# A burst of idle products in the load phase, and one burst's second group finished in two halves, in a fused GroupNorm, MLP and Fourier filter block on 8 cores

**Profile.** How to read it: one execution, slowest core, us unless ns; L and a number is a source line. 1 busy time by engine, 2 the same in 40 slices (tenths; PEclk the granted TensorE clock), 3 DMA queues, 4 the chain that set the end, 5 groups by cost and what they waited for, 6 DMA issues and landing times.

```text
span 299.1 us, 5047 instructions; the slowest of 8 cores (296.4 to 299.1 us)
## 1 busy us (share of the span) xinstructions
PE 249.5 (83%) x2048; PEld 127.6 (43%) x2048; DVE 195.5 (65%) x264; ACT 162.6 (54%) x187; POOL 99.0 (33%) x86
## 2 busy tenths in 40 slices
PE   0200058799999999999999999999999999999990
PEld 0000057665445554555445444444445545244460
DVE  0697987786645574556525577887797555588481
ACT  1300004485568655775565777776668556587730
POOL 0100000164123321332122355566667213445441
PEclk9999999999999999999999999999999999999997
DMA  7999999910000000000000068889888899865537
GB/s 198 318 347 340 351 335 320 315 50 1 2 0 0 2 0 2 0 0 2 1 2 0 7 205 262 251 267 285 261 261 260 209 295 321 303 233 213 213 121 267
DMA packets 13991, 51.00 MB, mean 171 GB/s; under 512 B 1552, under 2 KB 2064, under 8 KB 12048
## 3 DMA queue, kind: packets, MB, share of 16 engines
q1 hardware_dynamic: 13536, 50.06, 51.3%
q10 hardware_dynamic: 432, 0.62, 0.6%
HBM read 33.89 MB, written 16.78 MB: 169 GB/s over the span
## 4 chain that ended last, share of the span: by engine, by line
PE 74%; DMA 18%; DVE 3%; ACT 1%; issue 1%; SPq 0%; DVEq 0%
PE slots L715 38%; DMA image<-x 18%; PE slots L689 12%; PE slots L694 10%; PE slots L699 10%; PE slots L740 5%; DVE image L588 1%; ACT hid L427 1%; DVE stats L604 1%; SPq L325 0%; DVE sums L569 0%; DVE xl L551 0%; DVE image L578 0%; DVEq L151 0%; PE slots L767 0%
## 5 line engine op out<-in xcount | busy, mean ns | idle before, releaser
L427 ACT ACTIVATE hid<-slots,small 128x1024 f32<-128x1024 f32 x128 | 131.5, 1121 | 58.4 <-PE slots L699 58.4
L715 PE MATMUL slots<-hid,small 128*64 128x512 f32 x512 | 118.6, 600 | 0.0
L557 DVE STREAM_TRANSPOSE image<-slots 128x512 f32<-128x512 f32 x63 | 66.8, 1060 | 72.0 <-PE slots L715 72.0
L406 POOL TENSOR_SCALAR xh<-image,nmean 128x512 fp32r<-128x512 f32 x61 | 59.3, 977 | 90.9 <-PE slots L699 88.4
L551 DVE SCALAR_TENSOR_TENSOR xl<-image,nmean,xh 128x512 fp32r<-128x512 f32 x64 | 64.0, 1044 | 0.8 <-POOL xh L406 0.7
L715 PEld LDWEIGHTS slots<-hid,small 128*64 128x64 f32 x512 | 33.5, 136 | 69.7 <-issue 46.8
L689 PE MATMUL slots<-xh,w1h 64*128 64x512 f32 x256 | 53.5, 414 | 0.0
L694 PE MATMUL slots<-xh,w1l 64*128 64x512 f32 x256 | 50.4, 389 | 0.0
L699 PE MATMUL slots<-xl,w1h 64*128 64x512 f32 x256 | 50.3, 388 | 0.0
L604 DVE BATCH_NORM_STATS2 stats<-image 128x6 f32<-128x512 f32 x59 | 36.5, 681 | 15.0 <-DMA image<-x 14.9
L780 PE MATMUL slots<-wconv 128*128 128x128 f32 x110 | 18.0, 321 | 31.9 <-DVE stats L604 31.0
(11 more groups left out here) (41 smaller groups left out, 49.2 us busy)
## 6 DMA issues: line engine op xcount, KB each, us to landing
image<-x SPq DMA_DIRECT2D x15, 1024.0 KB, 12.2
sums<-xo SPq DMA_DIRECT2D x16, 512.0 KB, 6.5
out<-sums SPq DMA_DIRECT2D x16, 512.0 KB, 5.4
image<-xo SPq DMA_DIRECT2D x12, 384.0 KB, 11.4
out<-image SPq DMA_DIRECT2D x12, 384.0 KB, 3.2
image<-xo SPq DMA_DIRECT2D x4, 512.0 KB, 12.5
sums<-xo SPq DMA_DIRECT2D x4, 384.0 KB, 5.5
out<-sums SPq DMA_DIRECT2D x4, 384.0 KB, 4.2
```

What stands on the lines that cost most here:

```text
L406: nc.gpsimd.tensor_scalar(xh[:, c % RING_X], image[:, c], nmean[:], 1.0, ALU.add, ALU.mult).then_inc(high_ready, 1)
L427: nc.scalar.activation(hid_of(u), h_of(u), ACT.Gelu, bias=b1[:, u % SETS:u % SETS + 1]).then_inc(gelu_done, 1)
L557: V.transpose(turned(c), y_of(c)).then_inc(transposed, 1)
L715: last = T.matmul(y[i * C:(i + 1) * C], w2[:, m], hid_of(u)[:, i], start=m == 0, stop=m == SETS - 1)
```

**Old kernel.**

| | before |
|---|---|
| timed runs, median (lowest to highest) | 300.62 us (300.33 to 300.84) |
| profiled execution, its own time | 300.95 us |
| span of the slowest core in it (core 2) | 299.1 us |
| spans of the eight cores | 296.4 to 299.1 us |
| mean granted TensorE clock of the cores | 0.991 to 0.997 |
| TensorE busy (matmuls) | 249.5 us, 83% of the span |
| VectorE, ScalarE, GpSimd busy | 195.5, 162.6, 99.0 us |
| bytes moved, core 2 | 51.00 MB, mean 171 GB/s |

**Task.**

```python
def _L0_conv_ref(x, w1, b1, w2, b2, cweight):      # P = 4
    h = jnp.einsum('bchw,oc->bohw', x, w1) + b1[None, :, None, None]
    h = jax.nn.gelu(h, approximate=False)
    y = jnp.einsum('bchw,oc->bohw', h, w2) + b2[None, :, None, None]
    b, c, H, W = y.shape
    y = y.reshape(b, c, H // P, P, W // P, P).transpose(0, 2, 4, 3, 5, 1)
    yf = jnp.fft.rfft2(y.astype(jnp.float32), axes=(3, 4), norm='ortho')
    yf = yf * (cweight[..., 0] + 1j * cweight[..., 1])
    y = jnp.fft.irfft2(yf, s=(P, P), axes=(3, 4), norm='ortho')
    return y.transpose(0, 5, 1, 3, 2, 4).reshape(b, c, H, W)

def _gn(v, G=32, eps=1e-5):
    g = v.reshape(B_, G, C_ // G, H_, W_)
    m, s = mean and variance of g over (2, 3, 4)
    return ((g - m) / jnp.sqrt(s + eps)).reshape(v.shape)

x = x + _L0_conv_ref(_gn(x), w1, b1, w2, b2, cweight)
```

**Change tried.** Three things. First, 24 idle products are put on TensorE right behind the wait for the taps, ahead of the paced ones. Second, in the last burst ScalarE signals after each half of its copy of the second group (group 27), GpSimd adds half by half, and SyncE stores half by half. Third, the counts in waits that come behind these signals are raised by one.

```diff
+IDLE_EARLY = 24
...
+COPIES_DONE = IN_BURSTS // NI - 1 + CH
...
             if done in COPIED_STEPS:
-                return z_copied, IN_BURSTS // NI + COPIED_STEPS.index(done) + 1
+                return z_copied, COPIES_DONE + COPIED_STEPS.index(done) + 1
...
@@ sync
                 if n < IN_BURSTS and n % NI:
                     sp.wait_ge(copy_added, n // NI + 1)
                 else:
                     sp.wait_ge(z_added, added(n))
+                if n == IN_BURSTS - 1:
+                    for ch in range(CH):
+                        sp.wait_ge(copy_added, IN_BURSTS // NI + ch)
+                        sp.dma_start(used(out[:, n], n)[:, ch], sum_of(n)[:, ch]).then_inc(x_out[n % SUMS], 16)
+                    continue
                 sp.dma_start(used(out[:, n], n), sum_of(n)).then_inc(x_out[n % SUMS], 16)
...
-                stores = sum(n % SUMS == k for n in [*range(FIRST_LAST), *(of[0] for of in STEPS_OF)])
+                stores = sum(n % SUMS == k for n in [*range(FIRST_LAST), *[IN_BURSTS - 1] * (CH - 1),
+                                                   *(of[0] for of in STEPS_OF)])
...
@@ gpsimd, add_copy
                 pool.wait_ge(*landed(n))
+                if n == IN_BURSTS - 1:
+                    for ch in range(CH):
+                        pool.wait_ge(z_copied, k + 1 + ch)
+                        part = sum_of(n)[:, ch]
+                        nc.gpsimd.tensor_tensor(part, copy_of(k)[:, ch, 0:width(n)], part,
+                                                ALU.add).then_inc(copy_added, 1)
+                    return
                 pool.wait_ge(z_copied, k + 1)
...
@@ scalar, copy_burst
+                    if k == IN_BURSTS // NI - 1 and ch < CH - 1:
+                        last.then_inc(z_copied, 1)
                 last.then_inc(z_copied, 1)
...
-                act.wait_ge(copy_added, IN_BURSTS // NI + k)
+                act.wait_ge(copy_added, COPIES_DONE + k)
...
@@ tensor
                 if done == 2:
-                    pe.wait_ge(z_copied, IN_BURSTS // NI)
+                    pe.wait_ge(z_copied, COPIES_DONE)
...
             pe.wait_ge(wconv_ready, 1)
+            idle(IDLE_EARLY)
             for n, c in enumerate(COUNTED):
```

**After the run.** The kernel needs nearly the same time, 0.45% more.

The changed kernel is slower: 302.02 us against 300.38 us, ratio 1.0045 with a 95% interval of 1.0032 to 1.0058. The forecast was 300.3 us, within 299.6 to 301.2 us. One of the six executions after, at 335.97 us, was a slow one (four cores at a granted clock of 0.82 to 0.90); it is left out of the ratio, as such executions are in all ratios here, though not of the median.

What follows compares the result with a forecast made beforehand. TensorE was taken to bound the middle and the stores the end; minus 0.2 us at the head of the steps, minus 0.1 us in the queue and nothing for the idle products took 300.62 to 300.3 us, within 299.6 to 301.2 us.

Steps and rivals of the forecast that it cites:

- I expect almost nothing from the idle products: On TensorE ahead of the paced products: the 24 idle products fit into a gap and add nothing to the sum.
- the gap: On TensorE, from the taps written by 13.77 us to the first paced product at 40.53 us: 26.8 us.
- the estimated 11 us: Length of the 24 idle products at two records each and 0.23 us per record, ending near 25 us.
- The halves: minus 0.3 us: In group 27's copy, add and store: GpSimd starts some 0.5 us earlier; the gains are minus 0.2 and minus 0.1 us.
- 0.2 us at the head of the steps: At the first step stores behind group 27: they gain 0.1 to 0.2 us at most, counted as minus 0.2 us.
- 0.1 us in the queue: In the queue of seven step stores over 6.73 us: less crowding, counted as minus 0.1 us.
- The strongest way to the other side: In the store queue: the extra issue delays later ones by about 0.7 us, giving 301.3 us; slower by over 0.2%: 0.18.
- The bytes of group 27 were gone: Before the closing stores: DMA engines nearly empty from 290 to 292 us, so moving 384 KB forward shortens them little.
- The clock: At mm1 on TensorE: it starts at 60.34 us in any case, since it waits for the statistics; no change counted.

**Why the prediction was wrong.**

**The main cause.** The 24 idle products cost the time, although they run in a gap of 27 us. They lengthen TensorE's instruction stream by 96 product and weight-load records. In the kernel before, 16 blocks of 16 KB bring that stream, and the last one begins 1.4 to 2.5 us behind the first product of the steps. With the products, the sixteenth comes 2.3 to 2.6 us ahead of it, and a seventeenth 3.6 to 5.5 us behind it, from half a microsecond before TensorE's last product to 1.4 us behind it (its steps take 4.10 us). By then the last stores keep all 16 DMA engines busy at some 385 GB/s. Most engines are then done sooner (the mean rate falls below 150 GB/s 8.7 us behind the first product, and 9.3 us before), but a rest goes on at 25 GB/s, the rate of one engine, for 1.1 to 2.6 us (0.3 to 1.5 us before), and the kernel ends when the last store has landed. The 24 products alone gave a ratio of 1.0051; 24 products of 4 columns, 1.34 us of work, gave 1.0043; 16 such products gave 1.0038 with 17 transfers, and 8 gave 0.9992 with 16. So it is shown that the longer stream costs the time, and that the loss comes with the late block. That this block sits on the very engine that ends last is argued, from the rate and from its place: the later it begins, the longer the rest (1.3 us in the mean where it begins before 4.4 us, 2.4 us behind 5.1 us, over 32 cores).

The Trainium skill, in "Runtime: NRT & Kernel Launch", section "Instruction fetch mechanics", has the instructions brought in blocks of 16 KiB, 256 instructions each, through a DMA queue of the sequencer. By that, the traces agree: 16 transfers of 0.26 MB together before, 17 of 0.28 MB after, 240 to 247 product and weight-load records apart in the median of each run (116 to 374 singly). The section calls the cost of crossing a block "mostly hidden"; here one block more in the closing stores made the kernel 0.4 to 0.5% slower, and the measurement decides.

**"I expect almost nothing from the idle products."** This step failed: it put the idle products at nothing in the sum, and they cost about 1.5 us. That they fit into the gap and displace no product was right: they ran from 14.4 to 22.7 us, and mm1 waited for the statistics as before. They took 8.2 us and not the estimated 11 us, which matters to nothing. The estimate divided 4.82 us by 21 records, but that row was cut off where its window ended: the whole group is 48 records in 8.54 us, which would have given 8.5 us. But the forecast counted only the time of TensorE and the transfers of data. The page before listed 16 transfers of instructions on a queue of their own, and their last one lay in the tail (the time from a core's first product of the steps to the end of its span); the forecast didn't ask where such transfers would move.

**The halves: minus 0.3 us.** The forecast had GpSimd start earlier and the bytes leave earlier, for 0.2 us at the head of the steps and 0.1 us in the queue. The first half was right and the gain was not measured. GpSimd started 0.73 us and not 1.20 us behind ScalarE, the store of the first half of group 27 was issued 1.2 us earlier than that of the whole, on all eight cores, and the extra issue did not delay the step stores: the first three still began 1.24, 1.75 and 2.54 us behind the first product, as on the undisturbed cores before. The halves alone gave a ratio of 1.0003 (0.9991 to 1.0016), which is 0.27 us faster to 0.48 us slower, so 0.3 us of gain is at best the edge of it. The strongest way to the other side, one more store in SyncE's queue for 301.3 us, was the wrong mechanism for that reason; its time was nearer than the forecast's by chance.

**"The bytes of group 27 were gone."** The forecast took this from the nearly empty DMA engines of core 2, 0.18 and 0.08 busy from 290 to 292 us. Most of its bytes had left, though the 384 KB store, issued at 287.96 us, landed only 5.0 us later; but the reading missed why the engines ran empty. SyncE issued nothing: one of its store issues took 2.46 us, over a transfer of TensorE's instructions of 2.30 us, and ended 0.37 us behind it. With the 24 products alone, which move that transfer away, the same store landed 2.6 us after its issue and the engines were 0.88 to 0.95 busy from 2.5 to 4.5 us behind the first product; with the halves alone they were 0.21 to 0.65 busy. On cores 2 and 3, where this issue ended last, 4.2 us behind the first product, the tail was 11.8 and 11.9 us; on the other six it was 10.3 to 10.9 us. So an instruction transfer most likely cost time in the tail of the kernel before already, and its trace could have shown it.

**The clock.** The forecast held mm1 to be untouched by the early burst. On seven of eight cores it was. On core 4 the granted clock fell to half just ahead of mm1 and held there for 3.4 us, which made that core 1.3 us longer, and it was the slowest one of the profiled execution. With the 24 products alone no core showed this in its profiled execution, and the ratio was the same, so it isn't the main cause. A low clock on the slowest core isn't tied to the burst alone either: in 3 of the 41 executions of the kernel before that the ratios of the experiments count, that core has a mean granted clock of 0.988 or 0.989 and a span of 299.5 to 300.0 us. How often the changed kernel does it can't be read from the means, as the burst lowers them on every core. The Trainium skill, "TensorE: Matmul & The Clock Gate", section "What's actually happening", holds that the array runs at 1.2 GHz by default and that activity raises it to 2.4 GHz; the two levels are those of this trace.

**What stays open.** The mean span of the timed runs grew by 1.2 us with 24 products of either kind (298.12 to 299.33 and 299.35 us), while the mean tails of the profiled executions grew by 0.7 us. The other 0.5 us wasn't located against the kernel before, of which no profiled execution stands beside those of the experiments. Against the halves alone, profiled on the same chip, it mostly is: the mean span of the timed runs is 1.4 us longer with the products (297.97 us with the halves) and the mean tail 1.1 us (10.52 and 11.59 us). Nor is it shown why an engine that has 16 KB more, about 0.65 us at 25 GB/s (the transfer itself took at least 0.9 us), ends up to 2.6 us late. Why a store issue of SyncE waits for such a transfer on some cores and not on others is open too.

**What to carry to other kernels.**

Instructions that run in a gap aren't free when the stream of their engine is brought in blocks: look on the page at how many instruction transfers there are, and in the trace at where the last ones fall, before and after an edit anywhere in that engine's code. A block that lands in a stretch in which stores alone set the end can leave one DMA engine late, or hold up the next store issue, and a few instructions more or less on the engine can add or remove it. Before nearly empty DMA engines are taken for a lack of work, look at how long the issues in the queue took. An end of the span at 25 GB/s, a sixteenth of the full rate, is the sign of one late engine, and a control with the same number of almost empty instructions tells it from the work itself.

**What the runs showed of the hardware that was not expected.**

- The cost of a longer stream is a step: 32 records more cost nothing (ratio 0.9992), 64 more cost 0.38% (0.2% without three executions in which a core's clock was low), 96 more 0.43%, and 256 more, which put the last block back in its old place, 0.15%.
- On 30 of the 64 cores profiled, one issue of a store by SyncE took over 1.2 us across the last transfer of TensorE's instructions, where the shortest take 0.33 us. All 30 ended 0.30 to 0.42 us behind the end of that transfer. No run separates cause from coincidence, but the match holds for transfers of 0.9 to 2.4 us.
- On 27 of the 32 cores with the late seventeenth block it begins when TensorE's last product has begun, so no product needs it; on the other five 4 to 18 product and weight-load records are left.
- A transfer of 16 KB of instructions took 0.90 to 2.4 us in the tail, and 0.9 us in quiet stretches of the same runs.
- A granted clock of 1.00 in the profile doesn't tell the pace ahead of the first fall. In the kernel before, core 2 had 11 product records in the 2 us from 42 us, with 1.00 granted; core 4 after had 12 in the same stretch with 0.54 granted; and core 2 before had 18 in the 2 us from 46 us. So the half clock from 26.8 to 43.8 us after the early burst cost nothing that the kernel before did not have.
